# Two weight loads moved from SyncE's queue to ScalarE's queue at the start of a gated graph network

## The diff under test

The two loads of the weights leave SyncE's program, where they stood second and third, and stand at the head of ScalarE's program. The semaphores and those who wait for them stay as they are.

```diff
@@ block.sync
             load_x(0)
-            sp.dma_start(w_sb[:, :, :], w_T.rearrange("e (i g) -> e i g", i=2)).then_inc(s_w, 16)
-            sp.dma_start(wT_sb[:, :, :], weightT.rearrange("l e d -> e l d")).then_inc(s_weight, 16)
             load_x(1)
             sp.dma_start(columns_sb[:, :], columns).then_inc(s_columns, 16)
             load_adjacency(0)
@@ block.scalar
+            nc.scalar.dma_start(w_sb[:, :, :], w_T.rearrange("e (i g) -> e i g", i=2)).then_inc(s_w, 16)
+            nc.scalar.dma_start(wT_sb[:, :, :], weightT.rearrange("l e d -> e l d")).then_inc(s_weight, 16)
             act.wait_ge(s_warm, 1)
             nc.scalar.activation(r_sb[1][:, 0:1], warm[:, :], ACT.Sigmoid)
             act.wait_ge(s_ident, 1)
```

## The program it belongs to

```python
A = (adj != 0).astype(x.dtype)
h = x
for l in range(5):
    m = jnp.einsum('bnd,de->bne', h, weight[l])
    agg = jnp.einsum('bij,bid->bjd', A, m)
    gi = agg @ w_ih.T + b_ih
    gh = h @ w_hh.T + b_hh
    # i_r, i_z, i_n and h_r, h_z, h_n are the thirds of gi and gh
    r, z = sigmoid(i_r + h_r), sigmoid(i_z + h_z)
    n = tanh(i_n + r * h_n)
    h = (1.0 - z) * n + z * h
out = layernorm(x + h * mask[..., None])
```

## Where the time went without the edit

| | before |
|---|---|
| time, median of 3 (us) | 387.89 (387.52 to 388.38) |
| profiled execution, its time (us) | 389.27 |
| its span (us) | 387.4 |
| TensorE (PE) busy | 363.1 us, 94% |
| VectorE (DVE) busy | 318.5 us, 82% |
| ScalarE (ACT) busy | 287.8 us, 74% |
| GpSimd (POOL) busy | 247.1 us, 64% |
| share of DMA engines, queue 1 | 46.3% |
| w_sb, 384 KB, issue to landing | 4.4 us |
| wT_sb, 320 KB, issue to landing | 5.0 us |

### One profiled run, no edit

The page is one execution under the profiler, slowest core; times in us unless marked ns, Lnnn a source line. Parts: engine busy times, 40 slices in busy tenths (PEclk is TensorE's granted clock), DMA queues, the critical chain, the costliest instruction groups (busy, mean ns, idle before and its releaser), DMA issues.

```text
span 387.4 us, 6865 instructions
## 1 busy us (share of the span) xinstructions
PE 363.1 (94%) x2179; PEld 188.7 (49%) x2179; DVE 318.5 (82%) x631; ACT 287.8 (74%) x490; POOL 247.1 (64%) x268
## 2 busy tenths in 40 slices
PE   1999999999999999999999999999999999999940
PEld 1544555555555555555554555555555555555520
DVE  6989888889888878887788878778878888787786
ACT  3577777768888678888877776888887677767743
POOL 1795555555575576756665556788866555687773
PEclk9999999999999999999999999999999999999995
DMA  9667655445555646555324323355432233235304
GB/s 243 138 105 173 125 115 123 91 109 110 130 123 129 111 108 133 118 126 116 83 56 79 58 56 55 75 117 75 90 84 54 55 73 64 56 56 128 91 27 136
DMA packets 118195, 38.68 MB, mean 100 GB/s; under 512 B 84624, under 2 KB 118032, under 8 KB 118160
## 3 DMA queue, kind: packets, MB, share of 16 engines
q1 hardware_dynamic: 117632, 38.00, 46.3%
q10 hardware_dynamic: 528, 0.26, 0.2%
HBM read 13.34 MB, written 4.19 MB: 45 GB/s over the span
## 4 chain that ended last, share of the span: by engine, by line
PE 85%; DVE 7%; issue 3%; POOL 3%; DMA 1%; ACT 1%; DVEq 0%; SPq 0%; ACTq 0%; POOLq 0%
PE P_r L339 8%; PE P_r L341 8%; PE P_r L340 8%; PE P_z L341 8%; PE P_z L340 8%; PE P_z L339 8%; PE P_agg L354 4%; PE P_agg L356 4%; PE P_in L339 4%; PE P_in L341 4%; PE P_in L340 4%; PE P_hn L340 4%; PE P_hn L341 4%; PE P_hn L339 4%; PE P_T L370 1%
## 5 line engine op out<-in xcount | busy, mean ns | idle before, releaser
L890 POOL TENSOR_TENSOR e_sb<-z_sb,hT 128x512 f32<-128x512 f32 x80 | 101.6, 1271 | 114.6 <-ACT z_sb L490 114.6
L490 ACT ACTIVATE z_sb<-P_z,bias_rz,scale 128x512 f32<-128x512 f32 x80 | 62.2, 777 | 63.5 <-PE P_z L341 63.3
L898 POOL TENSOR_TENSOR h_parts<-hT,h_parts 128x512 f16<-128x512 f32 x79 | 91.3, 1156 | 14.5 <-ACT h_parts L520 13.4
L626 DVE SCALAR_TENSOR_TENSOR t_sb<-P_hn,scale,r_sb 128x512 f32<-128x512 f32 x80 | 60.0, 750 | 45.4 <-ACT r_sb L499 45.2
L499 ACT ACTIVATE r_sb<-P_r,bias_rz,scale 128x512 f32<-128x512 f32 x80 | 62.2, 777 | 10.8 <-PE P_r L341 7.4
L611 DVE SCALAR_TENSOR_TENSOR P_in<-z_sb,P_in 128x512 f32<-128x512 f32 x80 | 55.5, 694 | 15.1 <-ACT P_in L504 14.8
L504 ACT ACTIVATE P_in<-P_in,columns_sb,scale 128x512 f32<-128x512 f32 x80 | 59.7, 746 | 5.0 <-DVE P_in L632 4.5
L618 DVE SCALAR_TENSOR_TENSOR hT<-P_in,scale,e_sb 128x512 f32<-128x512 f32 x80 | 59.4, 742 | 0.3 <-POOL e_sb L890 0.3
L632 DVE TENSOR_TENSOR P_in<-P_in,t_sb 128x512 f32<-128x512 f32 x80 | 55.3, 691 | 0.4
L637 DVE TENSOR_TENSOR g_lo<-P_agg,g_hi 128x512 f16<-128x512 f32 x80 | 54.5, 681 | 0.0
L511 ACT CAST g_hi<-P_agg 128x512 f16<-128x512 f32 x80 | 46.2, 577 | 1.9 <-PE P_agg L356 1.9
(11 more groups left out here) (125 smaller groups left out, 702.5 us busy)
## 6 DMA issues: line engine op xcount, KB each, us to landing
adj_sb<-in_adj SPq DMA_DIRECT2D x16, 256.0 KB, 3.4
nodes<-in_x SPq DMA_DIRECT2D x16, 256.0 KB, 3.0
out_h<-nodes SPq DMA_DIRECT2D x15, 256.0 KB, 2.5
hT<-in_xT SPq DMA_DIRECT2D x12, 256.0 KB, 3.3
h_nodes<-h_parts SPq DMA_TRANSPOSE x79, 3.1
raw<-in_xT SPq DMA_DIRECT2D x4, 256.0 KB, 5.6
w_sb<-in_w_T SPq DMA_DIRECT2D x1, 384.0 KB, 4.4
wT_sb<-in_weightT SPq DMA_DIRECT2D x1, 320.0 KB, 5.0
```

The lines of the kernel that those rows point to most:

```text
L490: nc.scalar.activation(z_sb[step % 2][:, :], P_z[:, :], ACT.Sigmoid, bias=column(bias_rz, 1), scale=scale_col(step, OUT)).then_inc(s_zsig, 1)
L626: nc.vector.scalar_tensor_tensor(out=t_sb[step % 2][:, :], in0=P_hn[:, :], scalar=scale_col(step, BHN), in1=r_sb[step % 2][:, :], op0=ALU. ...
L890: nc.gpsimd.tensor_tensor(e_sb[step % 2][:, :], z_sb[step % 2][:, :], hT[TILE[step]][:, :], ALU.mult).then_inc(s_e, 1)
L898: nc.gpsimd.tensor_tensor(lo(h_parts[buf(step)]), hT[TILE[step]][:, :], hi(h_parts[buf(step)]), ALU.subtract).then_inc(s_hlo, 1)
```

## Measured

About level: a run takes 0.22% more time than it did.

| | before | after |
|---|---|---|
| time, median of 20 runs each (us) | 388.14 (387.52 to 389.24) | 389.12 (388.29 to 389.67) |
| ratio after / before, 95% interval | | 1.0022 [1.0015, 1.0029] |
| profiled execution: time, span (us) | 389.27, 387.4 | 388.67, 386.5 |
| TensorE busy | 363.1 us, 94% | 363.0 us, 94% |
| w_sb, issue to landing (us) | 4.4 | 3.8 |

The kernel became slower by 0.22%, some 0.85 us. The two profiled executions stand the other way round (387.4 and 386.5 us of span): the one of before is among the slowest of its kernel, the one of after among the fastest. A pair of traces can show here what happens, and not how much; the size has to come from many executions.

A forecast was written before the change was run, and what follows sets the result against it. TensorE is 94% busy; only the first 9 us, ordered by DMA and VectorE, were concerned. Issues first 0 to +0.5 us, table load first about +1.2, weighed +0.4: 388.3 us, range 387.2 to 389.7.

The forecast's parts named there:

- wT_sb landing late: At the start, wT_sb lands at 7.0 to 7.8 us beside tile 1, a loss of 0 to 0.6 us.
- a chance that the table load goes first: On ScalarE, the 1.28 us table load delays the issues to 2.0 us; about +1.2 us in all, no separate chance given.
- the change can't give bandwidth: From 2 to 12 us the DMA engines are nine tenths busy at about 300 GB/s, so transfers share what they had.
- tile 0's delay covered: Tile 0's load may take 4.5 us, not 2.6; no loss, since VectorE waits for w_sb until 5.67 anyhow.
- a shift at the start reaches the end: A shift of the early chain through w_sb's landing and VectorE reaches TensorE's start, and so the end, nearly in full.

The follow-up runs named there:

- the change, issues 0.17 us later: The change with both weight loads placed behind the table load and first activation in ScalarE's program; against the kernel before 1.0013 [1.0003, 1.0023], median 388.92 us.

## Looking back

### Why the time rose by 0.22% where a rise of 0.1% was forecast

The main cause: tile 0, which VectorE needs first, landed 1.3 to 2 us later because the weights now travelled beside it, and VectorE's waits were too short to hide this. In both traces of the kernel before tile 0 landed 2.6 and 2.9 us after its issue, and its maximum began at 3.38 and 3.66 us. With the two weight loads on ScalarE's queue it took 4.6 us and the maximum began at 5.34. With w_sb alone moved it was 4.3 us and 5.00, and the time 0.17% above before. When VectorE took w_sb's maximum first, with both loads still moved, the mean span was that of before (386.65 and 386.58 us), and the time only 0.10% above before [-0.01%, 0.20%]. That interval touches the change's (0.15% to 0.29%). The mean spans of one session separate better: 386.58 before, 387.09 with w_sb moved and VectorE's order kept, 386.65 with both loads moved and the order turned round; the last two are 0.44 us apart (95% interval 0.22 to 0.66).

A landing 1.3 to 2 us late costs so much less because before the change VectorE had to wait for the weights anyhow, 1.61 us in one trace and 0.39 and 0.66 us in the other. The traces of the eight executions show what is left of it further on. TensorE can start the first aggregation (`P_agg`) only when VectorE has gone through the maxima, then `w_bound` (the bound on the folded weights, one small operation with two inputs), then the low part of tile 0's nodes; TensorE's own folding of the weights has to be over too. All times in us, the labels by what was changed:

| trace | tile 0 landed | wT_sb's maximum starts | w_bound takes | first P_agg starts | first new state starts | from there to the last store |
|---|---|---|---|---|---|---|
| before | 3.3 | 7.23 | 0.74 | 12.36 | 24.66 | 359.64 |
| before, second trace | 3.6 | 7.05 | 0.16 | 12.16 | 23.66 | 359.63 |
| 256 bytes on ScalarE's queue | 3.5 | 7.10 | 0.24 | 12.22 | 23.80 | 359.63 |
| w_sb alone moved | 5.0 | 7.16 | 0.74 | 12.28 | 23.98 | 359.65 |
| the change | 5.3 | 7.50 | 0.74 | 12.63 | 24.32 | 359.00 |
| the change, issues 0.17 us later | 5.1 | 7.31 | 0.74 | 12.43 | 24.11 | 359.65 |
| the change, w_sb's maximum first | 4.9 | 6.90 | 0.74 | 12.02 | 24.12 | 359.66 |
| the change, GpSimd's subtraction left out | 5.1 | 7.26 | 0.16 | 12.05 | 23.50 | 359.65 |

In the three traces in which tile 0 lands late and nothing else is changed (rows 4 to 6), wT_sb's maximum starts 0.1 to 0.45 us later than in the second trace of before, and w_bound takes 0.58 us more. The first trace of before is late as well, for reasons that have nothing to do with tile 0's landing: w_sb landed late, so that w_bound met the same collision, and TensorE worked at half its later pace until 14.3 us (below). So the start of a single trace does not measure the change; its mechanism can be read there.

The loads also moved less data at first. Added up over the slices from 1.5 to 4 us, the DMA engines moved 629 to 647 KB in the three traces with the weights on SyncE's queue, and 517 to 578 KB in the five with one or both of them on ScalarE's. Why, no run shows.

A second part lies outside the span. Time less span was 1.80 to 1.83 us in the kernel before (70 executions in two sessions), 2.00 with one small load added on ScalarE's queue, 1.97 with one large one, and 2.10 to 2.14 in all four kernels with two loads there. That is 0.3 of the 0.85 us. It goes with the number of transfers on that queue and not with their size (256 bytes cost as much as 384 KB). Where in the execution it is spent, no trace shows. The kernel with the small load alone had the full 0.2 us there and yet no longer time that could be measured (0.9999 [0.9986, 1.0012]).

The forecast was +0.4 us on the 387.89 us of three runs, and the measured rise is some 0.85 us, inside the stated range. That the direction was right is in part luck: the +0.4 us was added up from wT_sb landing late and from a chance that the table load goes first, and neither came; what did come had been put at nothing. Point by point:

- That the change can't give bandwidth was right: from 4 us on the DMA engines stayed nine tenths busy at about 300 GB/s, and before that they moved rather less than in the kernel before. What changed most is the order of the landings.
- The forecast put the loss on wT_sb, which was to land at 7.0 to 7.8 us. It landed at 6.88. This term was wrong: VectorE was not waiting for wT_sb when it came to it at 7.50.
- It called tile 0's delay covered: landing near 5, VectorE waiting for w_sb until 5.67 anyhow. This is the step that failed. Tile 0 landed at 5.32, so even against the first trace of before w_sb's maximum moved back by 0.3 us. And that trace was of an unlucky execution: with the same program another trace had w_sb's maximum at 4.74 us and wT_sb's at 7.05, with 0.66 us of waiting for wT_sb between. Against that trace, w_sb's maximum is 1.2 us late with the change and wT_sb's 0.45 us.
- It feared that the table load would stay ahead of the issues and push them to 2.0 us, worth +1.2 us. The issues ran first, at 0.72 and 1.18. And the fear itself was unfounded: in the kernel where the table load did start first, at 0.72, the issues ran at 0.89 and 1.32, while it was going on.
- It overlooked GpSimd. The later the scales of tile 0 come, the later GpSimd's subtraction of 1.15 us, and it then falls on VectorE's w_bound, 128 numbers that took 0.16 us alone and 0.74 us beside it. The late tile 0 brings this about in the change, but the collision is not the change's alone: the first trace of before has it too, because w_sb landed late there. With the subtraction left out, w_bound was back at 0.16 us, and the trace was 0.61 us ahead of one with the same landing of tile 0; the times of twelve executions don't show the gain. The Trainium skill, SBUF — State Buffer, section Who interferes with whom, has the rule: a VectorE instruction with two SBUF inputs contends with a GpSimd instruction that reads SBUF, and the one that issues first keeps the shared port to its end. The traces agree: in the change the subtraction ends at 10.22 us and w_bound at 10.24, and in all six traces where the two meet the ends are 0.00 to 0.02 us apart. The two traces of the kernel before, the first with the collision, the second without:

```profile
8.81 1.15 POOL L898 TENSOR_TENSOR h_parts<-hT,h_parts 128x512 f16<-128x512 f32 x1 [7.89 <-ACT h_parts L520]
...
9.23 0.74 DVE L785 SCALAR_TENSOR_TENSOR w_bound<-w_peaks 128x1 f32<-128x1 f32 x1
```

```profile
7.88 1.15 POOL L898 TENSOR_TENSOR h_parts<-hT,h_parts 128x512 f16<-128x512 f32 x1 [6.96 <-ACT h_parts L520]
...
9.14 0.16 DVE L785 SCALAR_TENSOR_TENSOR w_bound<-w_peaks 128x1 f32<-128x1 f32 x1
```

- That a shift at the start reaches the end was right. From the first new state (`hT` at line 618) to the issue of the last store the two traces of before have 384.30 - 24.66 = 359.64 and 383.29 - 23.66 = 359.63 us, and all traces but the change's lie between 359.63 and 359.66. The change's trace has 383.32 - 24.32 = 359.00.

The last number leads to why the two first profiles stood the wrong way round. The timelines of the kernel before, then of the change, near the end:

```profile
380.75 0.38 DVE L733 TENSOR_TENSOR newton<-rstd 128x8 f32<-128x8 f32 x1
381.16 0.40 DVE L736 SCALAR_TENSOR_TENSOR half<-newton,row_sum 128x8 f32<-128x8 f32 x1
381.59 0.39 DVE L741 SCALAR_TENSOR_TENSOR newton<-half 128x8 f32<-128x8 f32 x1
```

```profile
380.36 0.19 DVE L733 TENSOR_TENSOR newton<-rstd 128x8 f32<-128x8 f32 x1
380.58 0.17 DVE L736 SCALAR_TENSOR_TENSOR half<-newton,row_sum 128x8 f32<-128x8 f32 x1
380.79 0.19 DVE L741 SCALAR_TENSOR_TENSOR newton<-half 128x8 f32<-128x8 f32 x1
```

Three operations take 0.6 us longer in the first; seven of the eight traces of this study have the long form, the change's alone the short one. The other piece, 0.34 us (24.66 against 24.32), is at the start: TensorE's eight small matmuls of the first aggregation started 0.11 us apart in the trace of before and 0.055 us apart in that of the change (12.36 to 13.08 and 12.63 to 13.03 us), a factor of two, as between the two levels of TensorE's clock (1.2 and 2.4 GHz), though the profile gives the granted clock as 1.00 in both. TensorE had been busy without a gap since 9.1 us at the latest in either. Each trace goes over to the faster pace at its own time, the second of before at 12.3 us and the first only near 14.3 us. Neither piece is put down to the change, and why an execution gets the one or the other stays open.

What stays open besides: how the loss inside the span divides between the late maxima and the collision with GpSimd, and where the 0.3 us outside it are spent. The 0.55 us inside are only what is left of 0.85 when 0.3 is taken off; against the mean spans of before in the two later sessions (386.58 and 386.67) the change's 386.95 is 0.28 to 0.37 us longer.

### What to carry to other kernels

Here the DMA engines were already full, and a second queue only changed who landed first. Before a load is moved beside another, ask which of the two the waiting engine reads first, and turn that engine's order round with it. Here that won back the span (386.65 beside 386.58 us) and not the 0.3 us outside it, so no kernel was faster than the one before. A slack read from one trace of the first microseconds is no slack: here w_sb's maximum moved by 0.93 us between two traces of the same program. For an effect of a fifth of a per cent the traces give the mechanism and only many runs give the sign; these two traces alone gave the wrong one.

### What the hardware showed that was not expected

- A DMA issue on ScalarE does not wait for a table load that stands before it: issued at 0.89 us, with the load running from 0.72 to 2.00.
- Transfers on ScalarE's queue at the start lengthened the time outside the span, by 0.17 to 0.2 us for one, whether of 256 bytes or of 384 KB, and by 0.3 us for two.
- One and the same program shows w_sb's load taking 3.5 and 4.4 us, and its execution times spread over 3.25 us (387.04 to 390.29).
- A VectorE operation on 128 numbers took 0.16 us, and 0.74 us when it started in the middle of a GpSimd subtraction of 1.15 us.
